# An attention layer and its experts as one program per engine, with the splitting of the experts' weights spread over both

### What does this kernel compute?

```python
x = x + _L0_xattn_ref(_layernorm(x), ctx_2048, ...)   # q, k, v by fp8 inputs, layernorm per head, softmax, fp8 output projection
x = x + _L0_ffn_ref(_layernorm(x), gate_w, w1, w2, w3)

def _L0_ffn_ref(x, gate_w, w1, w2, w3):               # HIDDEN 256, FFN 512, E 8, TOP_K 2
    xf = x.reshape(-1, 256)
    weights, selected = jax.lax.top_k(jax.nn.softmax(xf @ gate_w.T), 2)
    weights = weights / weights.sum(axis=-1, keepdims=True)
    cw = jnp.einsum('tk,tke->te', weights, jax.nn.one_hot(selected, 8))
    out = jnp.zeros_like(xf)
    for e in range(8):
        y = jax.nn.silu(xf @ w1[e].T) * (xf @ w3[e].T) @ w2[e].T
        out = out + cw[:, e:e + 1] * y
    return out
```

### Which lines change?

There is one block. Each engine runs its attention program and then its experts' program, with semaphores where the second reads what the first left; the experts' tiles use the attention's buffers and PSUM banks. In the last batch only the up weights of experts 0 to 2 are split, the low part in halves over slots 2 to 7. The other splits stand in the experts' program: down 0, up 3 and down 1 ahead of the first tile, then up n+4 and down n+2 in the slot of tile n, and the loads that feed them stand in SyncE's program between the loads of the tiles' rows. At the end the rows are read back in pairs of batches into eight buffers, one of the two halves by SyncE and the other by ScalarE, and both store.

The lines of both functions that only moved by their indentation are left out.

```diff
+def expert_up(eng, m, wup, e):
+    eng.dma_start(m.w_raw[:, e % 2, :, :].rearrange("p c n -> p (c n)"), wup[e]).then_inc((m.xw_in0, m.xw_in1)[e % 2], 16)
+
+def expert_down(eng, m, wdown, e):
+    eng.dma_start(m.wp_raw[:, e % 2, :, :], wdown[e].rearrange("p (c n) -> p c n", c=UH)).then_inc((m.xp_in0, m.xp_in1)[e % 2], 16)
 ...
 # attention, sync
-            for e in range(2, E_):
-                sp.wait_ge(s.xw_lo, e - 1)
-                expert_up(e)
-            for e in range(2, E_):
-                if e < 6:
-                    sp.wait_ge(s.xw_lo, E_ - 1 + (e - 2) // 2)
-                else:
-                    sp.wait_ge(s.xp_lo, e - 5)
-                expert_down(e)
+        for e in range(2, 5):
+            sp.wait_ge(m.xw_lo, e - 1)
+            expert_up(sp, m, wup, e)
 # attention, scalar
             def expert_high_parts(n):
-                e = n - NU * (B - 1) - 1
-                if 0 <= e < E_:
-                    act.wait_ge((s.xw_in0, s.xw_in1)[e % 2], 16 * (e // 2 + 1))
+            i = n - NU * (B - 1)
+            if i in (1, 3, 5):
+                e = i // 2
+                act.wait_ge((m.xw_in0, m.xw_in1)[e % 2], 16 * (e // 2 + 1))
                     act.wait_ge(s.proj, NU * (B - 1) + e + 1)
-                    nc.scalar.activation(w_hi[:, e, :, :], w_raw[:, e % 2, :, :], ACT.Copy, scale=WS).then_inc(s.xw_hi, 1)
-                e -= L_OUT
-                if 0 <= e < E_:
-                    ...
+                nc.scalar.activation(w_hi[:, e, :, :], w_raw[:, e % 2, :, :], ACT.Copy, scale=WS).then_inc(m.xw_hi, 1)
-            act.wait_ge(s.pads_sent1, 16 * (E_ - PADS_SP))
 # attention, vector
             def expert_low_parts(n):
-                e = n - NU * (B - 1) - 1
-                if 0 <= e < E_:
-                    dve.wait_ge(s.xw_hi, e + 1)
-                    nc.vector.scalar_tensor_tensor(out=w_lo[:, e, :, :], ...).then_inc(s.xw_lo, 1)
-                e -= L_OUT
-                if 0 <= e < E_:
-                    dve.wait_ge(s.xp_hi, e + 1)
-                    nc.vector.scalar_tensor_tensor(out=wp_lo[:, e, :, :], ...).then_inc(s.xp_lo, 1)
+            i = n - NU * (B - 1)
+            if 2 <= i < 8:
+                e, c = (i - 2) // KC, i % KC
+                dve.wait_ge(m.xw_hi, e + 1)
+                last = nc.vector.scalar_tensor_tensor(out=w_lo[:, e, c, :], in0=w_raw[:, e % 2, c, :], scalar=WS, in1=w_hi[:, e, c, :],
+                                                      op0=ALU.mult, op1=ALU.subtract)
+                if c == KC - 1:
+                    last.then_inc(m.xw_lo, 1)
 # attention, gpsimd
-            pool.wait_ge(s.sent0, 16 * B)
-            pool.wait_ge(s.sent1, 16 * B)
 # experts, sync
                     sp.dma_start(xg[:, u, :], m.rows[bass.ds(start, P), :]).then_inc(x_in[u], 16)
+            if isinstance(r, int):
+                n = R * r + u
+                if n + 5 < E_:
+                    sp.wait_ge(m.xw_lo, n + 4)
+                    expert_up(sp, m, wup, n + 5)
+                if n + 2 < E_:
+                    sp.wait_ge(m.xp_lo, n + 1)
+                    expert_down(sp, m, wdown, n + 2)
+        sp.wait_ge(a.s.row_ok, 1)
+        sp.wait_ge(a.s.sent0, 16 * B)
+        sp.wait_ge(a.s.sent1, 16 * B)
+        sp.wait_ge(a.s.pads_sent1, 16 * (E_ - PADS_SP))
             rounds(sp, slot, NT)
-            for b in range(B):
-                if b >= R:
-                    sp.wait_ge(s.sum1, b - R + 1)
-                sp.dma_start(yy[:, b % R, :, :], src[b]).then_inc(y_in[b % R], 16)
+        all_sent(sp)
+        for i in range(B // PAIR):
+            rows_back(sp, i, 0)
+        for i in range(0, B // PAIR, 2):
+            result(sp, i, s.stored0)
+        sp.wait_ge(s.stored0, 16 * B // PAIR // 2)
 # experts, tensor: ahead of the products of the first tiles
+                if isinstance(r, int) and R * r + u < 2 * R:
+                    pe.wait_ge(m.xw_lo, R * r + k + 1 if R * r + u < 2 * R - 1 else E_)
 ...
+                if isinstance(r, int) and R * r + u < 2 * R:
+                    pe.wait_ge(m.xp_lo, R * r + k + 1 if R * r + u < 2 * R - 1 else E_)
 # experts, scalar: at the end of a tile's slot (vector: up_low and down_low in the same places)
+            if isinstance(r, int):
+                n = R * r + u
+                if n + 4 < E_:
+                    up_high(n + 4)
+                if n + 2 < E_:
+                    down_high(n + 2)
+        nc.scalar.activation(warm[:, :], m.ident[:, 0:1], ACT.Silu)
+        down_high(0)
+        up_high(3)
+        down_high(1)
             rounds(act, slot, LAST)
-            for b in range(B):
-                act.wait_ge(s.sum1, b + 1)
-                act.dma_start(out[b], m.h_all[:, b, :]).then_inc(s.stored, 16)
+        all_sent(act)
+        for i in range(B // PAIR):
+            rows_back(act, i, 1)
+        for i in range(1, B // PAIR, 2):
+            result(act, i, s.stored1)
 # build
-        attention(nc, m, x, ...)
-        experts(nc, m, out)
+        first, left = attention(nc, es, m, x, ...)
+        second = experts(nc, es, m, left, wup, wdown, out)
+        block = es.enter_context(nc.Block())
+        @block.sync
+        def _(sp):
+            first.sync(sp)
+            second.sync(sp)
 ...
```

More of the change, by code:

```diff
@@ L952, in experts, with sb, ps, sem @@
-def experts(nc: bass.Bass, m, out):
+    def sb(name, shape, dt=fp32):
+        return es.enter_context(nc.sbuf_tensor(name, shape, dt))
+    def ps(name, shape, dt=fp32):
+        return es.enter_context(nc.psum_tensor(name, shape, dt))
+    def sem(name):
+        return es.enter_context(nc.semaphore(name))
+    mark = sb("mark", [P, 1])
+    amark = sb("amark", [P, 1])
+    pmark = sb("pmark", [P, K_TOP])
+    rin = sb("rin", [P, 4 * KC])
+    xsc = sb("xsc", [P, 4 * KC])
+    xbi = sb("xbi", [P, 4 * KC])
@@ new lines, in attention @@
+    lnq = sb("lnq", [P, 2, 2])
+    rsm = sb("rsm", [P, 2 * NH])
+    ws = sb("ws", [P, 2, NL])
+    epsw = sb("epsw", [P, 2, NL])
+    neghalf = sb("neghalf", [P, NL])
+    psc = sb("psc", [P, 1])
+    w_sum = sb("w_sum", [P, NU, KC * NL])
+    w_mean = sb("w_mean", [P, NU, KC * NL])
+    xst = sb("xst", [P, 6])
+    xmv = sb("xmv", [P, 2])
+    xr = sb("xr", [P, 2])
+    xc = sb("xc", [P, H])
+    tT = sb("tT", [P, KC, P])
+    xyb = sb("xyb", [P, 4 * KC, P], bf16)
+    xm = sb("xm", [P, 4 * KC, P], bf16)
@@ new lines, in attention @@
+    xs = sb("xs", [P, 4 * KC, P], bf16)
+    xq = sb("xq", [P, 4, KC, P], bf16)
+    ctx_raw = sb("ctx_raw", [P, KC, P])
+    ctx_hi = sb("ctx_hi", [P, KC, P], f16)
+    ctx_lo = sb("ctx_lo", [P, KC, P], f16)
+    work = sb("work", [P, 4 * LW])
+    raw = work[:, 0:2 * LW].rearrange("p (a n) -> p a n", a=2)
+    qn = work[:, 2 * LW:].rearrange("p (a n) -> p a n", a=2)
+    sq = sb("sq", [P, LW])
+    ssum = sb("ssum", [P, NL])
+    svar = sb("svar", [P, NL])
+    sfac = sb("sfac", [P, 2, NL])
+    vv = sb("vv", [P, NU, KW])
@@ new lines, in attention @@
+    qkT = sb("qkT", [P, 2, LW])
+    nmax = sb("nmax", [P, 2, UH])
+    esum = sb("esum", [P, 2, UH])
+    rinv = sb("rinv", [P, 2, UH])
+    pp = sb("pp", [P, 2, UH, P])
+    pT = sb("pT", [P, 2, UH, P])
+    yb = sb("yb", [P, UH * P], bf16)
+    ym = sb("ym", [P, UH * P], bf16)
+    ya = sb("ya", [P, UH * P], bf16)
+    catq = sb("catq", [P, 2, UH * P], bf16)
+    gate = sb("gate", [P, KC, E_])
+    upper32 = sb("upper32", [P, P])
+    upper = sb("upper", [P, P], bf16)
+    ones = sb("ones", [P, P], bf16)
@@ new lines, in attention @@
+    hst = sb("hst", [P, 6])
+    hmv = sb("hmv", [P, 2])
+    hr = sb("hr", [P, 2])
+    row = sb("row", [P, K_TOP, RW])
+    x2T = sb("x2T", [P, KC, P])
+    lg = sb("lg", [P, E_])
+    top = sb("top", [P, 8])
+    topi = sb("topi", [P, 8], u32)
+    topf = sb("topf", [P, 8])
+    dl = sb("dl", [P, 1])
+    ed = sb("ed", [P, 1])
+    den = sb("den", [P, 1])
+    pr = sb("pr", [P, K_TOP])
+    chosen = sb("chosen", [P, K_TOP, E_])
+    member = sb("member", [P, E_], bf16)
+    rank = sb("rank", [P, 2, E_])
@@ new lines, in attention @@
+    place = sb("place", [P, E_])
+    placed = sb("placed", [P, K_TOP, E_])
+    posf = sb("posf", [P, K_TOP])
+    posi = sb("posi", [P, K_TOP], i32)
+    padi = sb("padi", [P, E_], i32)
+    cnt = sb("cnt", [P, E_])
+    half = sb("half", [P, E_])
+    tiles = sb("tiles", [P, E_])
+    scan = [sb(f"scan{i}", [P, E_]) for i in range(3)]
+    skip = sb("skip", [P, E_])
+    expf = sb("expf", [P, NT])
+    rowf = sb("rowf", [P, NT])
+    rowg = sb("rowg", [P, NT])
+    past = sq[:, 0:NT * E_].rearrange("p (t e) -> p t e", e=E_)
@@ new lines, in attention @@
+    jump = sq[:, NT * E_:2 * NT * E_].rearrange("p (t e) -> p t e", e=E_)
+    tail = sb("tail", [P, K_TOP, 2])
+    ps_qkv = ps("ps_qkv", [P, 1024])
+    ps_q, ps_kv = ps_qkv[:, 0:QW], ps_qkv[:, QW:QW + 2 * KW]
+    ps_qT = ps("ps_qT", [P, 512])
+    ps_kT = ps("ps_kT", [P, 512])
+    ps_s = ps("ps_s", [P, 512])
+    ps_pT = ps("ps_pT", [P, 512])
+    ps_o = ps("ps_o", [P, 512])
```

(239 more changed lines are left out.)

1538 lines of the change are left out of this document (626 added, 912 removed).

### Where does the old version spend its time?

One profiled execution on the slowest core, in us unless ns is written; L12 is line 12 of the kernel. 1 busy time (PEld: TensorE's weight loads), 2 busy tenths in 40 slices (PEclk: granted clock), 3 DMA queues, 4 the chain that ended last, 5 costly groups with the idle time before them and its releaser, 6 DMA issues. The chain is left out here.

```text
span 1086.9 us, 23400 instructions
## 1 busy us (share of the span) xinstructions
PE 950.6 (87%) x6578; PEld 724.7 (67%) x6579; DVE 888.8 (82%) x2330; ACT 839.8 (77%) x2284; POOL 540.3 (50%) x467
## 2 busy tenths in 40 slices
PE   1579999999999999999999999999967279999990
PEld 0257787877778787777778787777756146666660
DVE  6999999999999999999999999999998624444434
ACT  4789998989999898989989898998985234444440
POOL 3555556565656656565665656566452302222220
PEclk9689999999999999999999999999998589999995
DMA  9500200000000000000000000000243211111107
GB/s 352 241 1 2 97 31 11 7 15 0 15 5 10 10 5 15 0 15 1 14 10 5 15 0 15 0 15 10 79 160 122 59 50 59 58 58 58 58 35 237
DMA packets 25577, 52.84 MB, mean 49 GB/s; under 512 B 3408, under 2 KB 19024, under 8 KB 23344
## 3 DMA queue, kind: packets, MB, share of 16 engines
q1 hardware_dynamic: 19696, 40.38, 10.8%
q0 software_dynamic: 3408, 9.34, 2.4%
q10 hardware_dynamic: 2432, 2.63, 0.7%
HBM read 40.90 MB, written 13.42 MB: 50 GB/s over the span
## 5 line engine op out<-in xcount | busy, mean ns | idle before, releaser
L921 POOL TENSOR_TENSOR sfac<-svar,neghalf 128x6 f32<-128x6 f32 x128 | 254.9, 1991 | 180.1 <-DVE svar L752 178.8
L356 PE MATMUL ps_qkv<-w_parts,xq 128*128 128x512 f16 (+1 forms) x1024 | 194.1, 334 | 23.1 <-DVE w_parts L600 13.8
L525 ACT ACTIVATE pp<-ps_s,nmax 128x128 f32<-128x128 f32 x512 | 185.7, 406 | 18.5 <-DVE nmax L735 16.1
L913 POOL TENSOR_TENSOR pp<-pp,rinv 128x512 f32<-128x512 f32 x128 | 134.1, 1048 | 124.8 <-DVE rinv L731 124.4
L356 PEld LDWEIGHTS ps_qkv<-w_parts,xq 128*128 128x128 bf16 x1024 | 101.8, 100 | 80.7 <-issue 28.7
L388 PE MATMUL ps_y<-wp_parts,catq 128*128 128x256 f16 x1024 | 136.1, 277 | 3.4 <-DVE catq L798 3.4
L338 PE MATMUL ps_s<-qkT 128*128 128x128 f32 x1024 | 137.0, 277 | 0.0
L400 PE MATMUL ps_o<-pT,vv 128*128 128x256 f32 x512 | 133.4, 383 | 0.2 <-DVE yb L740 0.2
L338 PEld LDWEIGHTS ps_s<-qkT 128*128 128x128 f32 x1024 | 126.1, 194 | 0.2 <-issue 0.2
L553 ACT ACTIVATE qkT<-ps_qT,lnq 128x512 f32<-128x512 f32 x128 | 103.9, 812 | 28.7 <-PE ps_kT L415 28.7
L525 ACT ACTIVATION_READ_ACCUMULATOR pp<-ps_s,nmax 128x1 f32 x512 | 122.8, 244 | 0.0
(11 more groups left out here) (170 smaller groups left out, 2038.4 us busy)
## 6 DMA issues: line engine op xcount, KB each, us to landing
w_raw<-in_wup SPq DMA_DIRECT2D x8, 1024.0 KB, 4.8
w_parts<-in_wunit SPq DMA_DIRECT2D x7, 1024.0 KB, 10.4
t_xg<-rows SPq DMA_DIRECT2D x39, 129.0 KB, 2.0
t_yy<-ybuf SPq DMA_DIRECT2D x16, 256.0 KB, 4.3
wp_parts<-in_wpunit SPq DMA_DIRECT2D x7, 512.0 KB, 16.6
ctx_raw<-in_ctxT SPq DMA_DIRECT2D x16, 128.0 KB, 2.1
wp_raw<-in_wdown SPq DMA_DIRECT2D x4, 512.0 KB, 4.6
w_raw<-in_wdown SPq DMA_DIRECT2D x4, 512.0 KB, 3.7
```

The lines of the kernel that those rows point to most:

```text
L356: last = nc.tensor.matmul(dst, xq[:, version, c, :], wt[:, u, c, lo:lo + w], start=(c == 0 and half == 0), stop=(c == KC - 1 and half == 1))
L525: last = nc.scalar.activation(pp[:, k % 2, j, :], ps_s[:, j * P:(j + 1) * P], ACT.Exp, bias=nmax[:, k % 2, j:j + 1], scale=1.0, accum_out= ...
L913: nc.gpsimd.tensor_tensor(pp[:, k % 2, :, :], pp[:, k % 2, :, :], rinv[:, k % 2, :].unsqueeze(2).to_broadcast([P, UH, P]), ALU.mult).then_ ...
L921: nc.gpsimd.tensor_tensor(sfac[:, k % 2, :], svar[:, :], neghalf[:, :], ALU.pow).then_inc(s.fac, 1)
```

### How fast was the old version?

| | us |
|---|---|
| median of three runs | 1090.3 (1089.92 to 1090.64) |
| the profiled execution's own time / its span | 1088.7 / 1086.9 |

### Faster or slower?

New time over old: 0.9867, so faster.

The kernel takes 1075.49 us (median, 1074.73 to 1077.00) against 1090.47 us (1089.92 to 1091.01) for the kernel before in the same measurement; the ratio is 0.9867 with a 95% interval of 0.9854 to 0.9879, so 13 to 16 us faster. The profiled execution took 1074.73 us with a span of 1072.9 us, 14.0 us under the span of before; it is the fastest of the four executions of this kernel. Its busy sums hardly moved (TensorE 950.6 to 947.4 us, VectorE 888.8 to 887.4 us, ScalarE 839.8 to 838.9 us): the gain is in order and waits, not in work.

The account below looks back on a forecast made before the run. The prediction took VectorE to bound the last attention batch, and VectorE's splits and ScalarE's in-order load waits to lengthen the first tiles. From 1090.3 us, -14 - 4 + 8 - 4 = -14 us gave 1076 us, range 1065 to 1086.

Parts of the forecast that it names:

- Last batch and drain: Last attention batch and the drain behind it: fewer expert-weight splits on VectorE there, gain about 14 us.
- Nearly one for one: Last attention batch: VectorE, busy 25.20 of 27 us, has its added work lengthen the batch by almost that work's time.
- The six slots: Last attention batch: up splits in halves make each of six slots some 1.1 us shorter.
- the two removed up splits: Behind the last batch's six slots: two up splits fewer; with the shorter slots, about 10 us gained.
- The down splits in the drain: Drain after the last batch: of 9.8 us of down splits moved out, only 4 us counted as gain.
- TensorE and the routing's chain: Drain after the last batch: these also bind there, so only 4 of 9.8 us of down splits count.
- The meeting: Between attention and experts: semaphores replace all engines' meeting, so the first tile's load starts some 4 us earlier.
- mostly into that gap: Between attention and first tile: three splits fit largely into the time before the first tile.
- The first tiles: Experts' tiles 0 to 3: four slots of about 6.5 us instead of 4.55 us, 8 us lost.
- The other reason: Tiles 0 to 3: ScalarE blocks in order on a late down-matrix load; next rows queue behind 1.5 MB of weights.
- The loss that was feared: First six tiles: loads and splits lock, 10 us each, TensorE's clock lower: plus 25 us, 1093 us; slower given 0.10.
- The end: Final read-back and stores: 6 MB issued at once from two queues should end some 4 us earlier.

### Why was the prediction right?

The forecast was 1076 us and the kernel takes 1075.5 us. The main cause is that VectorE's splits left the last batch and its drain: that brought 15.9 us, and with VectorE's splits cut to one column in the kernel before it took 1072.4 instead of 1091.0 us, while cutting ScalarE's splits brought 1.1 us. About half of it, 7.4 us, was given back in the experts' first tiles, and the new end brought 4.1 us. Two of the four terms were right in size, and the two that were not erred in opposite directions; that the total came within 1 us is partly luck.

**Last batch and drain, forecast 14 us, measured 15.9 us.** The reason given, that VectorE had no slack there, is shown by the two cuts. Its parts were sized less well. "Nearly one for one" is wrong for the first microsecond: a whole split of 2.28 us lengthened a slot by 1.31 us (5.97 to 7.28 us) and a half of 1.22 us by 0.24 us (to 6.21 us), so about 1.0 us of slack in each slot swallowed the first of it, and from there on it is one for one. The forecast took VectorE's load from an earlier batch, 25.20 of 27 us or 5.6 us in a slot of 5.97 us; the last batch has only 4.9 us of VectorE's other work in a slot. The six slots still gained 6.4 us, as forecast; the two removed up splits behind them brought some 1.6 us where some 3.4 us had been counted. The down splits in the drain, counted with 4 us, were worth about 7.8 us. That TensorE and the routing's chain would hide the rest held for the two splits behind the last token sum, and not for the six ahead of it. Read by the starts of the same operation in the last five slots of the drain (before 825.82, 832.32, 836.05, 841.35, 845.00; after 817.76, 822.15, 824.75, 828.51, 831.01 us), four splits of 1.22 us, 4.9 us in all, shortened the drain by 5.9 us, and two more that stood ahead of the last token sum by 2.1 us. Together that is 8.0 us for 7.4 us of splits, more than their own time. TensorE, too, ran faster there: its granted clock was 0.83 to 0.85 in every 10 us from 810 to 850 us before, and 0.94 and 1.00 from 810 to 830 us after; with VectorE's splits alone cut from the kernel before it was 1.00 there. No run separated the clock's part of the gain.

**The meeting, forecast 4 us, measured 1.4 us.** This is the step that failed. The row of the padding writes, 861.66 us with 5.25 us for four, was read as the time in which they were under way; it is the time of their issue. The writes land later (the median from issue to landing is 4.0 us on ScalarE's queue and 3.4 us on SyncE's in the kernel before, 3.8 and 3.3 us in the kernel after), and the first row load has to wait for them with or without a meeting. Before, SyncE waited 2.4 us for that landing and 1.2 us for the last engine at the meeting. The load starts 7.2 us after the table of tiles before and 5.6 us after, 1.6 us earlier instead of 4. What the missing meeting does bring is room: a load of ScalarE's function table and three splits (849.84 to 857.54 us) run while the padding and the first rows land. With the meeting put back alone the kernel took 1079.7 us, 2.6 us more by the ratios and 4.2 us by the medians; in its trace the row load starts 0.8 us later, counted from the table of tiles, and the first product 3.7 us later, behind those splits. So the new kernel would lose about the forecast's 4 us with a meeting, but for another reason than the one given. The forecast had the splits "mostly into that gap", and that much held.

**The first tiles, forecast 8 us lost, measured 7.4 us.** Tiles 0 to 4 start at 858.21, 866.00, 871.77, 878.12 and 884.30 us, 6.5 us apart on average, as forecast; the next two steps are 4.57 and 4.55 us. Two reasons had been given. The splits are the main one: with them cut to a column in the tiles' slots the kernel took 1069.7 us, 5.8 us less. The sum that was forecast, 3.5 us of splits and 1.7 us of other work on VectorE against 4.55 us on TensorE, would give 2.6 us in four tiles, so the size of the whole was right and its division was not. VectorE was not full either: it was busy for 7.2 to 7.7 of every 10 us from 860 to 890 us. The trace points to the order as well: ahead of tile 1 TensorE stood idle for 2.73 us until VectorE had made the low part of the tile's rows. That stands behind two splits in VectorE's program, the second of them waited for ScalarE's half of the work, and that for its load. No run separates the order from the time. The other reason, ScalarE's waiting in order for a load and rows queued behind weights, is visible (5.8 us of ScalarE's idle time between 855 and 885 us, 3.2 us of it at once) but small by itself: with the loads cut to 64 columns the kernel took 1074.5 us, 0.9 us less by the medians and 1.7 us by the ratios. In that run's trace the first four tiles took 2.7 us less, and the fifth took 1.7 us of it back behind 2.04 us in which TensorE stood idle, with its granted clock down to 0.50. The loss that was feared, 10 us for each of six tiles, did not come, though TensorE's lower clock did reach the second tile: the first six products of tile 1 took 2.74 us, against 1.47 us before, behind those 2.73 us in which it stood idle (granted clock 0.71 from 860 to 870 us).

**The end, forecast 4 us, measured 4.1 us.** With the old order put back alone the kernel took 1081.0 us, 4.6 us more by the ratios and 5.5 us by the medians. Its loads waited 11.2 us for sums, and the DMA engines moved 279 to 281 GB/s in the middle of the stretch, against 352 to 360 GB/s in the new order. The Trainium skill, page "DMA: Bandwidth & Descriptors", section "Issuing engines are not separate DMA queues", states that DMAs from different engines run on the same 16 DMA engines and that a second issuing engine saves issue time alone. By that the second queue can have brought no more than issue time. The trace agrees as far as the sixteen read-backs are issued within 4.7 us (1052.08 to 1056.75 us), where before they took 18.7 us, 12.2 us of them waits for sums; no run here separates the second queue, the pairs of batches and the absent waits.

**The sum.** -14 - 4 + 8 - 4 had been forecast, and -15.9 - 1.4 + 7.4 - 4.1 = -14.0 us was measured between the traces (15.0 us between the medians). The total was closer than its terms: 2.6 us too much for the meeting and 1.9 us too little for the splits nearly cancelled, and that is luck.

### What carries over to other kernels?

Where two engines are both busy for over 97% of a stretch, cut the suspected work to one column on each in turn, with the waits kept: here one cut was worth 18.5 us and the other 1.1 us, which no busy share told. Work that has to be somewhere is cheapest where its engine idles for another reason (here a stretch of 7.7 us in which the padding and the first rows landed), next where a slot has slack below its length. Past that slack it cost its full time in the attention's last slots, and in the experts' first tiles more than the sums of work told; there the next tile's input stood behind the splits in the same engine's program. A row of DMA issues gives the time of issuing, and what waits for them waits for the landing.

### What did the runs show of the hardware?

- Four writes of 129 KB at addresses from registers take 4.4 us to issue on one queue (5.3 us on SyncE's before): each issue takes 0.52 to 0.70 us, and they stand some 1.3 us apart. They land 3.3 to 4.0 us after their issue (medians). With four on each of two queues, their landing is what the first row load waited for last.
- A split of 128x2048 takes 2.28 us on VectorE and one of 128x1024 takes 1.22 us; cut to one column it takes 0.15 us in the trace of the run without VectorE's splits.
- With VectorE's splits out of the kernel before and nothing else changed, TensorE's granted clock from 810 to 830 us was 1.00 instead of 0.83 to 0.85, with TensorE busy for 16.1 of these 20 us instead of 12.9. This fits a drain that lost more to the splits than their own time, but was not tested by itself.
